# Counting the expert comparisons with two strided sums, and handing the routing over two blocks earlier

**Profile.** How to read it: one execution, slowest core, us unless ns; L and a number is a source line. 1 busy time by engine, 2 the same in 40 slices (tenths; PEclk the granted TensorE clock), 3 DMA queues, 4 the chain that set the end, 5 groups by cost and what they waited for, 6 DMA issues and landing times. The chain is left out here.

```text
span 660.3 us, 10108 instructions; the slowest of 8 cores (654.7 to 660.3 us)
## 1 busy us (share of the span) xinstructions
PE 608.3 (92%) x3490; PEld 410.6 (62%) x3490; DVE 466.4 (71%) x760; ACT 444.9 (67%) x558; POOL 304.7 (46%) x536
## 2 busy tenths in 40 slices
PE   4678999999999999989999998999999899998696
PEld 1256777888778777756677776666665334443452
DVE  2767888876866777866578967877896676740864
ACT  6554777677777777787667678766656666677532
POOL 0345857746617716821660583075064226060544
PEclk9776999999999999999999999999999999999899
DMA  7100001000000000000000000000004000022023
GB/s 164 30 0 1 1 0 21 1 0 1 0 1 1 1 0 1 0 1 1 0 1 1 0 1 1 0 1 1 0 5 118 1 1 2 2 86 89 0 101 87
DMA packets 9234, 12.03 MB, mean 18 GB/s; under 512 B 4458, under 2 KB 5290, under 8 KB 9162
## 3 DMA queue, kind: packets, MB, share of 16 engines
q1 hardware_dynamic: 8176, 10.78, 6.1%
q0 software_dynamic: 784, 0.34, 0.4%
q10 hardware_dynamic: 224, 0.26, 0.3%
HBM read 11.42 MB, written 0.29 MB: 18 GB/s over the span
## 5 line engine op out<-in xcount | busy, mean ns | idle before, releaser
L1229 ACT ACTIVATE ga.attn<-at.banks 128x1024 f32<-128x1024 f32 x128 | 131.4, 1027 | 119.4 <-PE at.banks L962 101.9
L1521 DVE TENSOR_TENSOR over.attn_lo<-ga.attn,ga.attn_hi 128x1024 fp32r<-128x1024 f32 x128 | 164.5, 1285 | 4.1
L1549 DVE TENSOR_REDUCE at.peaks<-at.banks 128x1 f32<-128x512 f32 x144 | 96.1, 687 | 66.6 <-PE at.banks L1025 47.9
L1231 ACT ACTIVATE ga.attn<-ga.attn 128x1024 f32<-128x1024 f32 x128 | 135.9, 1062 | 4.1
L960 PE MATMUL at.banks<-at.qhi,ga.khi 128*128 128x512 f32 x256 | 112.0, 437 | 1.3 <-DVE ga.klo L1507 0.7
L974 PE MATMUL at.banks<-ga.attn_hi,ga.Vhi 128*128 128x512 f32 x256 | 109.6, 428 | 0.0
L1266 ACT ACTIVATE at.probs<-at.banks 128x512 f32<-128x512 f32 x144 | 82.4, 597 | 30.6 <-PE at.banks L1051 25.2
L962 PE MATMUL at.banks<-at.qhi,ga.klo 128*128 128x512 f32 x256 | 102.6, 401 | 0.0
L961 PE MATMUL at.banks<-at.qlo,ga.khi 128*128 128x512 f32 x256 | 102.5, 400 | 0.0
L1517 DVE CAST ga.attn_hi<-ga.attn 128x1024 fp32r<-128x1024 f32 x128 | 97.3, 760 | 6.4 <-ACT ga.attn L1231 6.0
L975 PE MATMUL at.banks<-ga.attn_hi,ga.Vlo 128*128 128x512 f32 x256 | 101.0, 395 | 0.0
(11 more groups left out here) (265 smaller groups left out, 824.2 us busy)
## 6 DMA issues: line engine op xcount, KB each, us to landing
over.spread<-routed SPq DMA_DIRECT2D x12, 160.0 KB, 3.6
tok.x<-x SPq DMA_DIRECT2D x7, 256.0 KB, 6.9
over.spread<-routed SPq DMA_DIRECT2D x6, 256.0 KB, 4.2
over.spread<-routed SPq DMA_DIRECT2D x4, 224.0 KB
over.w1raw<-w SPq DMA_DIRECT2D x2, 340.0 KB, 5.3
over.w3raw<-w SPq DMA_DIRECT2D x2, 340.0 KB, 7.3
over.spread<-routed SPq DMA_DIRECT2D x10, 64.0 KB
over.down<-w SPq DMA_DIRECT2D x1, 576.0 KB, 8.4
```

What stands on the lines that cost most here:

```text
L1229: act.activation(attn[:, i % SLOTS, :], both, ACT.Relu).then_inc(relu_made, 1)
L1231: act.activation(attn[:, i % SLOTS, :], attn[:, i % SLOTS, :], ACT.Square).then_inc(squared, 1)
L1521: dve.tensor_tensor(attn_lo[:, i % SLOTS, :], attn[:, i % SLOTS, :], attn_hi[:, i % SLOTS, :].bitcast(F32), ALU.subtract).then_inc(lo_made, 1)
L1549: dve.tensor_reduce(peaks[:, h, c:c + 1], bank(step), AX.X, ALU.max).then_inc(taken_by_dve, 1)
```

**Old kernel.**

| what | value |
|---|---|
| median of 3 runs | 662.16 us (661.09 to 662.20) |
| the profiled execution, its own time | 662.11 us |
| span of its slowest core (core 5) | 660.3 us |
| spans of the 8 cores | 654.7 to 660.3 us |
| PE (TensorE matmul) busy | 608.3 us (92%) |
| DVE (VectorE) busy | 466.4 us (71%) |
| ACT (ScalarE) busy | 444.9 us (67%) |
| POOL (GpSimd) busy | 304.7 us (46%) |
| first matmul of the expert stage | at 612.92 us |
| granted TensorE clock from 624 to 628 us and from 628 to 632 us | 0.77 and 0.81 of full speed |
| granted TensorE clock from 632 to 656 us | 1.00 |

**Reference program.**

```python
NE, TOPK = 8, 2
probs = softmax(flat @ router_w.T, axis=-1)
tp, ti = jax.lax.top_k(probs, TOPK)
tp = tp / (jnp.sum(tp, axis=-1, keepdims=True) + 1e-09)
weights = jnp.sum(tp[..., None] * jax.nn.one_hot(ti, NE), axis=1)
out = jnp.zeros_like(flat)
for e in range(NE):
    hh = silu(flat @ w1[e].T) * (flat @ w3[e].T)
    out = out + weights[:, e:e + 1] * (hh @ w2[e].T)
return x + out
```

**Patch.** The comparisons are written with a row length of 9 inside one array of 72 places for each row of the input, whose unused places are zero and whose first 8 places hold the limit. Read with a row length of 8 they stand under the expert that is later in the pair, and read with a row length of 9 under the one that is earlier. Two reductions (over 56 and over 64 places for each row of the input) take the place of 14 additions and two memsets for each half. The comparison with the limit and the product with the probabilities become one instruction. GpSimd clears the array and writes the limit once, early in the attention stage. The choice takes three steps (after blocks 4, 5 and 6) in place of four, and the transpose of the weights stands after block 7 in place of block 9.

```diff
+COMPARED = NE * (NE - 1) + 2 * NE
+
+def clear_comparisons(eng, chain, b):
+    chain.then(eng.memset(b["no_less"][:], 0.0))
+    chain.ready()
+    chain.then(eng.tensor_copy(b["no_less"][:, :, 0:NE], bcast(b["limit"][:], 1, CT)))
+    chain.ready()
...
     for gap in range(1, NE):
-        chain.then(dve.tensor_tensor(no_less[:, gap - 1, :, 0:NE - gap], prob[:, :, 0:NE - gap], prob[:, :, gap:NE], ALU.is_ge))
-    for count in (b["ahead"], b["behind"]):
-        chain.then(dve.memset(count[:], 0.0))
+        first = gap * (NE + 1)
+        chain.then(dve.tensor_tensor(no_less[:, :, first:first + NE - gap], prob[:, :, 0:NE - gap], prob[:, :, gap:NE], ALU.is_ge))
     chain.ready()
-def count_experts(dve, chain, b, gaps):
-    for gap in gaps:
-        for count, part_of in ((b["ahead"], slice(gap, NE)), (b["behind"], slice(0, NE - gap))):
-            chain.then(dve.tensor_tensor(count[:, :, part_of], count[:, :, part_of], b["no_less"][:, gap - 1, :, 0:NE - gap], ALU.add))
-        chain.ready()
...
-    chain.then(dve.tensor_tensor(ahead[:], ahead[:], b["behind"][:], ALU.subtract))
+    earlier = no_less[:, :, NE:NE * NE].rearrange("p t (g e) -> p t e g", e=NE)
+    later = no_less[:, :, 0:NE * (NE + 1)].rearrange("p t (g e) -> p t e g", e=NE + 1)[:, :, 0:NE, :]
+    chain.then(dve.tensor_reduce(ahead[:], earlier, AX.X, ALU.add))
+    chain.then(dve.tensor_reduce(behind[:], later, AX.X, ALU.add))
     chain.ready()
-    chain.then(dve.tensor_tensor(ahead[:], ahead[:], bcast(b["limit"][:], 1, CT), ALU.is_lt))
+    chain.then(dve.tensor_tensor(ahead[:], ahead[:], behind[:], ALU.subtract))
     chain.ready()
-    chain.then(dve.tensor_tensor(prob[:], prob[:], ahead[:], ALU.mult))
+    chain.then(dve.scalar_tensor_tensor(out=prob[:], in0=ahead[:], scalar=0.0, in1=prob[:], op0=ALU.is_lt, op1=ALU.mult))
     chain.ready()
...
-ROWS_AT, ROUTE_AT, RANK_AT, WEIGHTS_AT = 2, 3, (4, 5, 6, 7), 9
+ROWS_AT, ROUTE_AT, RANK_AT, WEIGHTS_AT = 2, 3, (4, 5, 6), 7
...
                 elif g == RANK_AT[2]:
-                    count_experts(dve, chain, b, range(1, NE))
-                elif g == RANK_AT[3]:
                     pick_experts(dve, chain, b, ranked)
```

More of the change, by code:

```diff
@@ L440, in compare_experts @@
     for gap in range(1, NE):
-        chain.then(dve.tensor_tensor(no_less[:, gap - 1, :, 0:NE - gap], prob[:, :, 0:NE - gap], prob[:, :, gap:NE], ALU.is_ge))
-    for count in (b["ahead"], b["behind"]):
-        chain.then(dve.memset(count[:], 0.0))
+        first = gap * (NE + 1)
+        chain.then(dve.tensor_tensor(no_less[:, :, first:first + NE - gap], prob[:, :, 0:NE - gap], prob[:, :, gap:NE], ALU.is_ge))
     chain.ready()
-def count_experts(dve, chain, b, gaps):
-    for gap in gaps:
-        for count, part_of in ((b["ahead"], slice(gap, NE)), (b["behind"], slice(0, NE - gap))):
-            chain.then(dve.tensor_tensor(count[:, :, part_of], count[:, :, part_of], b["no_less"][:, gap - 1, :, 0:NE - gap], ALU.add))
-        chain.ready()
-def pick_experts(dve, chain, b, ranked):
-    prob, ahead, top = b["prob"], b["ahead"], b["top"]
-    chain.then(dve.tensor_tensor(ahead[:], ahead[:], b["behind"][:], ALU.subtract))
+def pick_experts(dve, chain, b, ranked):
+    prob, ahead, behind, top, no_less = (b[name] for name in ("prob", "ahead", "behind", "top", "no_less"))
+    earlier = no_less[:, :, NE:NE * NE].rearrange("p t (g e) -> p t e g", e=NE)
+    later = no_less[:, :, 0:NE * (NE + 1)].rearrange("p t (g e) -> p t e g", e=NE + 1)[:, :, 0:NE, :]
+    chain.then(dve.tensor_reduce(ahead[:], earlier, AX.X, ALU.add))
+    chain.then(dve.tensor_reduce(behind[:], later, AX.X, ALU.add))
     chain.ready()
-    chain.then(dve.tensor_tensor(ahead[:], ahead[:], bcast(b["limit"][:], 1, CT), ALU.is_lt))
+    chain.then(dve.tensor_tensor(ahead[:], ahead[:], behind[:], ALU.subtract))
     chain.ready()
-    chain.then(dve.tensor_tensor(prob[:], prob[:], ahead[:], ALU.mult))
+    chain.then(dve.scalar_tensor_tensor(out=prob[:], in0=ahead[:], scalar=0.0, in1=prob[:], op0=ALU.is_lt, op1=ALU.mult))
     chain.ready()
@@ L709, in __init__ @@
         self.routed = [nc.dram_tensor(f"routed{n}", (NE, CH), F32, kind="Internal").ap() for n in range(HALVES)]
-        self.b = {"prob": m.sb("prob", [P, CT, NE]), "no_less": m.sb("no_less", [P, NE - 1, CT, NE]),
+        self.b = {"prob": m.sb("prob", [P, CT, NE]), "no_less": m.sb("no_less", [P, CT, COMPARED]),
                   "ahead": m.sb("ahead", [P, CT, NE]), "behind": m.sb("behind", [P, CT, NE]),
@@ L1465, in _ @@
                     parts.make_late(pool, chain, weights, ident)
+                    clear_comparisons(pool, chain, b)
                     pool.sem_inc(parts_made, 1)
@@ L1604, in rank @@
                 dve.wait_ge(exp_made, n + 1)
+                dve.wait_ge(parts_made, 1)
                 compare_experts(dve, chain, b)
-                count_experts(dve, chain, b, range(1, NE))
                 pick_experts(dve, chain, b, ranked)
```

**After the run.** Change in run time: -0.4%.

| | before | after |
|---|---|---|
| median of 18 runs | 662.79 us | 660.44 us |
| ratio of the times, 95% interval | | 0.996 (0.9943 to 0.9977) |
| profiled execution, its own time | 662.11 us | 658.73 us |
| span of the slowest core | 660.3 us (core 5) | 656.9 us (core 7) |
| PE busy, DVE busy | 608.3, 466.4 us | 606.0, 462.0 us |

The kernel became faster by 0.4%, which is 2.7 us of 662.79, with a 95% interval of 1.5 to 3.8 us. Now and then an execution is far slower than the rest (up to 721.33 us here); the ratios and mean times in this document leave such ones out.

What follows compares the result with a forecast made beforehand. It took the chain from the second half's choice through 28 transfers to set the end, TensorE a close second. TensorE's waits, 0.48 plus 1.87 us, make 2.35; less bunched scalings, 2.1 us off gives 660.1 us, range 658.9 to 661.6.

Steps and rivals of the forecast that it cites:

- The transpose moves by 2.5 us: Second half's weights: the transpose moves from 632.43 to about 629.9 us, set by TensorE's eight sums; all transfers follow equally.
- The choice ends near 628.5 us: Second half's choice on VectorE: starts after block 6's scaling at 625.64 us, ends near 628.5 us instead of 632.29 us.
- More than TensorE can use: End of the expert stage: transfers coming 2.5 us earlier give more than TensorE's waits of 2.35 us in all.
- TensorE gains 0.48 us at the transpose and 1.87 us before the last sums: Expert stage: TensorE gains its wait for the old choice and its wait for the last products, 2.35 us in all.
- The shorter choice of the first half brings next to nothing: First half's choice: it also gets shorter but lies beside a busy TensorE, so it brings next to nothing.
- scalings that bunch: Expert stage: a little taken off the 2.35 us for scalings bunching behind TensorE, leaving a forecast of 2.1 us less.
- The strongest way to a slower kernel: Slow strided reductions end the choice after 631 us; TensorE waits before block 8, giving about 663.8 us; slower had chance 0.05.

**Why the prediction was right.**

It forecast 2.1 us less than 662.16 us, 660.1 us in a range of 658.9 to 661.6 us, and 660.44 us was measured; in ratio the gain was 0.4%, 2.7 us of the 662.79 us that the kernel before took over 18 runs. The main cause: the transpose of the second half's routing weights comes 2.6 us earlier in the expert stage (16.92 us after its first projection, 19.50 before), so the 30 transfers behind it hardly hold up TensorE at the end of the kernel any more. With the old count in the new places the stage went from 43.80 to 42.33 us, where the whole change brings 42.05, and the kernel took 2.0 us less. With the transpose put back behind block 9 and the short count kept, the kernel took 1.3 us less, and in its profiled execution, one with slow transfers, the stage took 43.93 us, as long as before. The second cause is the shorter count, above all in the attention stage (0.80 us).

Point by point:

- **The transpose moves by 2.5 us, and TensorE's sums, not the choice, set it.** Right: 2.6 us, straight behind the eight sums of products that precede it. The choice had ended 1.9 us ahead of it (15.04 against 16.92 us).
- **The choice ends near 628.5 us, some 3 us after block 6's scaling.** It took 2.4 us. I had priced the two strided reductions at 0.8 us; they took 0.59 and 0.62 us, 1.2 in all. I had also allowed up to 1 us for the first to wait, as the first addition did before. It did not wait, though GpSimd was in a product at the time (624.64 to 625.94 us; the rows stand in the last section). This agrees with the Trainium skill, page "SBUF — State Buffer", section "Who interferes with whom": a VectorE instruction with two inputs in SBUF contends with a GpSimd instruction that reads SBUF, and a reduction never does on trn2. The old first addition (two inputs) took 1.01 us beside GpSimd's product from 625.23 to 626.52 us, and its fellows without a product beside them 0.18 us.
- **More than TensorE can use.** Right in kind. The forecast said that 2.5 us earlier transfers are more than TensorE can gain from. When the transfers of the changed kernel waited for no choice at all, its stage stayed at 42.02 us, against 42.05.
- **TensorE gains 0.48 us at the transpose and 1.87 us before the last sums.** The first held on the seven cores compared (0.47 us at the median). The second was read from the slowest core alone and was mis-sized: over the cores it was 0 to 1.87 us, with a median of 0.45. Late transfers also held TensorE at a projection further ahead (0.68 us on core 6, 0.80 us on core 7), which I had not counted. Freeing the transfers in the kernel before shortened its stage by 1.04 us at the median, and the gain of the stage was 1.75 us, not 2.35.
- **The shorter choice of the first half brings next to nothing, as it lies beside a busy TensorE.** Wrong. From that choice to the expert stage the cores took 36.53 us before and 35.73 after: 0.80 us. TensorE had waited 0.42 us at the transpose of those weights, although the profile calls it busy. The stretch stayed at 36.53 us with the old count in the new places, and was 35.96 us with the short count and the second half's transpose put back, so the gain belongs to the count. On every core of both short-count kernels this transpose came 6.9 us after the start of the choice, against 7.35 us with the old count. That is 0.5 us; the other 0.3 us lie behind the transpose, where cores of one kernel differ by as much (28.87 to 29.17 us in the changed kernel), and are not assigned.

The two misses had opposite signs: the expert stage was given 2.1 us (2.35 us less a little for scalings that bunch) and gained 1.75, the attention stage was given nothing and gained 0.80. That they partly cancel is luck, so the close sum is no proof of its terms. The strongest way to a slower kernel, strided reductions that take several times 0.42 us so that TensorE waits ahead of block 8, did not come: the choice could have been about 1.7 us longer without touching TensorE. With the old count in the new places it was 2 us longer, and TensorE waited 0.22 us. The price given to that rival, 663.8 us, had no sum behind it and was too high: a choice that ends at 631 us holds the transpose some 1.2 us behind the sums that end at 629.90 us, which is 0.8 us more than the 0.48 us wait that it replaces, and the transfers would still come earlier.

**What to carry to other kernels.**

Where a short computation feeds a transfer that is needed much later, first ask where its hand-over stands in the order of the engine that takes it: moving the transpose was worth 1.5 us of the expert stage with the old arithmetic, while the new arithmetic without the move brought 1.3 us in the whole kernel, 0.6 of them in the attention stage. Do not judge such a stage by one traced execution: in that kernel the trace showed the expert stage as long as before and the two traced executions had the same mean span, 657.7 us, while over all timed runs the mean span fell by 1.9 us. Size a wait at the end over all cores, since the slowest one may show 1.87 us where the median shows 0.45. And a wait of 0.4 us on an engine that is over 90% busy is a gain like any other, so look for every place where the changed function is used.

**What the runs showed of the hardware that was not expected.**

A small VectorE addition or subtraction with two inputs that starts inside a GpSimd product lasts until the product is over: the subtraction took 1.28 us (to 630.94 us) beside a product that ended at 630.89 us, and 0.19 us once it was moved ahead of the scaling that released the product. The first addition of the old count did the same (core 5 of the kernel before):

```profile
625.23 1.29 POOL L1913 TENSOR_TENSOR ex.hidden<-ex.part,ex.act 128x512 f32<-128x512 f32 x1 [2.30 <-ACT ex.act L1874]
```

```profile
625.55 1.01 DVE L451 TENSOR_TENSOR keep.ahead<-keep.ahead,keep.no_less 128x28 f32<-128x28 f32 x1
```

The reductions were not stretched in that way. In the changed kernel the first took 0.59 us (624.89 to 625.48 us) inside this product (core 7), and over both halves and all cores it took 0.56 to 0.61 us:

```profile
624.64 1.30 POOL L1919 TENSOR_TENSOR ex.hidden<-ex.part,ex.act 128x512 f32<-128x512 f32 x1 [2.30 <-ACT ex.act L1880]
```

The reductions with 32 results took longer than one with 4 results over as many elements: 0.60 to 0.63 us for 256 elements into 32, against 0.42 us for 256 into 4. Whether the stride or the number of results costs the 0.2 us was not tried.

Cores of one execution come back to full clock at different times after the expert stage begins. Windows of 2 us on cores 7 and 1 of the changed kernel, from the start of the stage (busy time and number of instructions of PE, PEld, DVE, ACT and POOL, then TensorE's granted clock):

```profile
612.00:614.00 2.00, 1.67 (x4) 1.41 (x5) 1.37 (x11) 1.70 (x3) 0.00 (x0) 0.50 0.03 8
614.00:616.00 2.00, 2.00 (x6) 1.53 (x6) 1.86 (x6) 0.87 (x2) 0.37 (x1) 0.54 0.00 0
616.00:618.00 2.00, 2.00 (x13) 1.58 (x11) 1.45 (x3) 1.17 (x3) 2.00 (x2) 1.00 0.00 0
```

```profile
610.00:612.00 2.00, 1.37 (x3) 1.16 (x4) 1.40 (x10) 1.39 (x3) 0.00 (x0) 0.50 0.00 0
612.00:614.00 2.00, 2.00 (x6) 1.56 (x5) 1.79 (x8) 1.01 (x3) 0.07 (x1) 0.50 0.00 0
614.00:616.00 2.00, 2.00 (x6) 1.41 (x6) 1.11 (x2) 0.77 (x2) 2.00 (x2) 0.50 0.00 0
616.00:618.00 2.00, 2.00 (x14) 1.72 (x12) 0.94 (x2) 1.09 (x2) 1.69 (x2) 0.88 0.00 0
```

A clock of 0.50 is the 1.2 GHz level, 1.00 the 2.4 GHz one. TensorE had been idle for 1.99 us at the change of stage on both cores. Core 7 was back at full clock about 3.5 us after its first projection at 612.33 us, core 1 about 5.9 us after its own at 610.63 us (both worked out from the mean clock of the last window that is below 1.00). The first eight sums of core 1 began 15.08 us into the stage, those of core 7 13.41 us, and the stage of core 1 took 42.55 us against 42.02. Code that is the same up to that point came out differently: 1 of 8 cores had the late start in the kernel before, 5 of 8 with the old count in the new places. This luck of the clock is as large as the parts of the gain, and it is why the stages were compared on cores with the same start.
